# Self-attention of the last layer: 32 instead of 16 or 17 rows and columns for each head's slot in TensorE

**Trace summary.** One profiled execution on the slowest core, in us unless ns is written; L12 is line 12 of the kernel. 1 busy time (PEld: TensorE's weight loads), 2 busy tenths in 40 slices (PEclk: granted clock), 3 DMA queues, 4 the chain that ended last, 5 costly groups with the idle time before them and its releaser, 6 DMA issues. The chain is left out here.

```text
span 11243.7 us, 126895 instructions
## 1 busy us (share of the span) xinstructions
PE 8554.5 (76%) x40906; PEld 5937.8 (53%) x40906; DVE 5118.7 (46%) x17384; ACT 3270.9 (29%) x7332; POOL 3252.6 (29%) x3153
## 2 busy tenths in 40 slices
PE   7855555555569999999999972866667689998864
PEld 4634444444447777777777751555555533333532
DVE  4644444444433333333334347155455445553566
ACT  2222222222223333333333332123333222221212
POOL 0067777777730000000000006036666500000000
PEclk9877777777779999999999986968888867776976
DMA  2067777777730000000000001048988700000000
GB/s 67 9 184 203 203 203 203 203 203 203 203 114 4 4 3 4 4 3 4 4 3 4 4 1 68 3 103 178 174 180 183 157 1 1 1 1 22 18 11 15
DMA packets 310944, 887.71 MB, mean 79 GB/s; under 512 B 53586, under 2 KB 110550, under 8 KB 309091
## 3 DMA queue, kind: packets, MB, share of 16 engines
q0 software_dynamic: 245760, 805.50, 28.6%
q1 hardware_dynamic: 64964, 79.70, 2.2%
HBM read 870.70 MB, written 14.29 MB: 79 GB/s over the span
## 5 line engine op out<-in xcount | busy, mean ns | idle before, releaser
L949 PE MATMUL L0e_o_ps<-L0e_ring,L0e_diag 128*128 128x256 f32 x4096 | 1413.3, 520 | 1108.5 <-ACT L0e_diag L897 1108.5
L738 POOL DMA_INDIRECT L0e_ring<-in_L_table,L0e_idx x2048 | 2025.5, 989 | 648.5 <-issue 606.0
L949 PEld LDWEIGHTS L0e_o_ps<-L0e_ring,L0e_diag 128*128 128x128 f32 x4096 | 1090.3, 272 | 1439.8 <-ACT L0e_diag L897 1147.6
L836 DVE CUSTOM_DVE_ANT_0 L0e_ring<-L0e_ring,L0e_hn 128x256 f32<-128x256 f32 x2048 | 731.9, 421 | 1337.8 <-DMA L0e_ring<-in_L_table,L0e_idx 1333.0
L1280 PEld LDWEIGHTS L1a_misc_ps<-L1a_V,L1a_PT 128*128 128x128 f32 (+1 forms) x9216 | 1129.6, 195 | 264.0 <-issue 214.3
L738 POOL DMA_INDIRECT L2e_ring<-in_L_table,L2e_idx x1024 | 1001.1, 978 | 500.9 <-issue 298.7
L1280 PE MATMUL L1a_misc_ps<-L1a_V,L1a_PT 128*128 128x64 f32 (+1 forms) x9216 | 1115.3, 276 | 38.4 <-ACT L1a_PT L1517 38.4
L1236 PE MATMUL L1a_s_ps<-L1a_kT,L1a_qT 128*128 128x512 f32 x2048 | 1012.4, 617 | 0.0
L1587 POOL TENSOR_TENSOR x_res<-x_res,L1n_rows 128x256 f32 x32 | 27.5, 896 | 3399.1 <-DVE L1n_rows L1568 3399.1
L949 PE MATMUL L2e_o_ps<-L2e_ring,L2e_diag 128*128 128x256 f32 x2048 | 563.7, 437 | 465.4 <-ACT L2e_diag L897 464.9
L1462 ACT ACTIVATE L1a_E<-L1a_s_ps,L1a_nmax 128x1101 f32<-128x1101 f32 x512 | 604.5, 1181 | 959.5 <-DVE L1a_nmax L1374 959.5
(11 more groups left out here) (490 smaller groups left out, 12606.4 us busy)
## 6 DMA issues: line engine op xcount, KB each, us to landing
L0e_ring<-in_L_table,L0e_idx POOLq DMA_INDIRECT x2048, 3.7
L1m_task<-in_L_tasks SPq DMA_DIRECT2D x8, 2048.0 KB, 7.5
L2e_ring<-in_L_table,L2e_idx POOLq DMA_INDIRECT x1024, 6.9
L0x_n_dram<-L0p_Nst SPq DMA_DIRECT2D x16, 308.0 KB
L3x_n_dram<-L3p_Nst SPq DMA_DIRECT2D x16, 308.0 KB
L0x_N<-L0x_n_dram SPq DMA_DIRECT2D x4, 1152.0 KB, 9.3
L3x_N<-L3x_n_dram SPq DMA_DIRECT2D x4, 1152.0 KB, 9.1
x_res<-in_x SPq DMA_DIRECT2D x1, 4096.0 KB
```

What stands on the lines that cost most here:

```text
L738: pool.indirect_dma_start(ring[:, (c % RC) * K + i, :], None, table, bass.IndirectOffsetOnAxis(ap=idx[u][:, e:e + 1], axis=0)).then_inc(ga ...
L836: tr = dve.tensor_tensor_reduce(down, down, hn[u][:, :], 1.0, 0.0, ALU.mult, ALU.add, dot[:, e:e + 1])
L949: mm = pe.matmul(o_ps[u][:, :], diag[:, c % 2, i, :], ring[:, (c % RC) * K + i, D:2 * D], start=(c == 0 and i == 0), stop=(c == NC - 1 and ...
```

**Timings so far.**

| | before |
|---|---|
| median of 3 runs (lowest to highest) | 11245.41 us (11238.26 to 11259.15) |
| profiled execution: its own time, its span | 11245.45 us, 11243.7 us |
| mean granted TensorE clock over the span | 0.833 |
| PE busy | 8554.5 us (76%), 40906 matmuls |
| DVE busy | 5118.7 us (46%) |
| ACT busy | 3270.9 us (29%) |
| POOL busy | 3252.6 us (29%) |

**Reference program.**

```python
def _mha(xq, xk, xv, Wq, bq, Wk, bk, Wv, bv, Wo, bo, causal):
    q = jnp.einsum('bsd,hde->bhse', xq, Wq) + bq[None, :, None, :]
    k = jnp.einsum('bsd,hde->bhse', xk, Wk) + bk[None, :, None, :]
    v = jnp.einsum('bsd,hde->bhse', xv, Wv) + bv[None, :, None, :]
    scale = 1.0 / jnp.sqrt(jnp.asarray(HD, q.dtype))
    scores = jnp.einsum('bhqe,bhke->bhqk', q, k) * scale
    if causal:
        mask = jnp.tril(jnp.ones((q.shape[2], k.shape[2]), bool))
        scores = jnp.where(mask, scores, jnp.finfo(scores.dtype).min)
    w = jax.nn.softmax(scores, axis=-1)
    out = jnp.einsum('bhqk,bhke->bhqe', w, v)
    out = out.transpose(0, 2, 1, 3).reshape(out.shape[0], out.shape[2], D)
    return out @ Wo + bo
h = _mha(x, x, x, Wq1, bq1, Wk1, bk1, Wv1, bv1, Wo1, bo1, causal=True)
out = _mha(h, encoder_k, encoder_v, Wq2, bq2, Wk2, bk2, Wv2, bv2, Wo2, bo2, causal=False)
```

**Change tried.** Three matmul forms of a slot are widened: both score passes take all 32 partitions of a slot as rows, and V gets 32 columns for each head, of which the 16th (counted from 0) is one and the last 15 are zero.

```diff
--- before.py
+++ after.py
@@ -1988,7 +1988,7 @@
     NH, HD, SLOT, HG = 16, 16, 32, 4
     NG = NH // HG
     NB_ = B * NG
-    VC = HD + 1
+    VC = SLOT
     QB = 512
     scale = HD ** -0.5
     steps = [(0, k) for k in range(4)] + [(1, k) for k in range(8)]
@@ -2109,7 +2109,8 @@
         def _(pool):
             for u in range(2):
                 pool.memset(mxs[u][:, :, :], 0.0)
-                pool.memset(V[u][:, :, :, HD:VC], 1.0)
+                pool.memset(V[u][:, :, :, HD:HD + 1], 1.0)
+                pool.memset(V[u][:, :, :, HD + 1:VC], 0.0)
             pool.memset(pm[:, :, :, :], MASKED)
             pool.memset(cmask[:, :, :], 0.0)
             pool.drain()
@@ -2131,7 +2132,7 @@
                 k = steps[s][1]
                 q0, w = span(s)
                 for j in range(HG):
-                    r = slice(j * SLOT, j * SLOT + HD + 1)
+                    r = slice(j * SLOT, (j + 1) * SLOT)
                     mm = pe.matmul(s_ps[:, j, 0:w], kT[n % 3][r, k * P:(k + 1) * P], qT[n % 3][r, q0:q0 + w],
                                    start=True, stop=True)
                 mm.then_inc(s_ready, 1)
@@ -2162,7 +2163,7 @@
                     pe.wait_ge(item_done, at["Q", n, 1] + 1)
                 for h in range(2):
                     j = 2 * pair + h
-                    r = slice(j * SLOT, j * SLOT + HD)
+                    r = slice(j * SLOT, (j + 1) * SLOT)
                     mm = pe.matmul(a_ps[:, h, 0:z - a], qT[n % 3][r, i * P:(i + 1) * P], kT[n % 3][r, a:z],
                                    start=True, stop=True)
                 mm.then_inc(a_ready, 1)
```

**Outcome.** Change in run time: -1.3%.

The kernel after took 11101.07 us (median of 4 runs, 11091.77 to 11103.31), the kernel before 11241.83 us in the same comparison (4 runs, 11234.55 to 11259.15): a ratio of 0.9871, 95% interval 0.9854 to 0.9888. On another chip the ratio was 0.9865 (0.9847 to 0.9883). That is about 1.3% faster. The prediction was 11150 us with a range of 11085 to 11255.

A forecast was written before the change was run, and what follows sets the result against it. TensorE was taken to bound the last layer's self-attention, busy 1040.88 of 1125 us. Three quarters of 607 us at the lower clock turning warm, at 22% less time, would save 100 us: 11150 us, range 11085 to 11255.

The forecast's parts named there:

- TensorE sets the pace in this stage: Last layer's self-attention: TensorE busy 1040.88 of 1125 us, against 551.73 us for VectorE and 327.63 us for ScalarE.
- Being busy was not enough for the higher clock: In one 30 us stretch TensorE was busy for 29.12 us and yet its clock stayed at 0.50.
- The sign from which the prediction took its cause: TensorE's clock was said to rise by the end of four matmuls with all 128 rows and columns, taking 3.78 us.
- Half-filled slots keep the clock down: TensorE matmuls filling 16 or 17 rows or columns of each slot keep the clock low; filled ones hold it up longer.
- The size: Warm takes 22% less time; all 607 us at the lower clock turned warm gives 133 us, three quarters 100 us.
- The cost of wider loads of V is small: V's weight loads, 32 columns instead of 17: about 12 ns more for each of 1536, 18 us if unhidden; most is hidden.
- The slots work side by side: Eight value matmuls took 1.91 us at the lower clock, against 3.4 us one after the other; fuller slots add nothing there.
- The rival: Clock goes by slots in use, unchanged; wider V loads and fill cost time: 11267 us. Chance of over 0.2% slower: 0.08.

**Why the prediction was right, and where its steps were off.**

The kernel got faster by 1.3%, 141 us, because the two score passes take 32 rows of each 32-row slot instead of 16 or 17, though the added rows add only products that are zero, and TensorE then keeps its 2.4 GHz clock for longer. With both score passes widened and V left alone the kernel took 0.9859 of the time before (0.9843 to 0.9876), the same as with the whole change, and the mean granted clock in the stretch of the heads rose from 0.73 to 0.88.

- **TensorE sets the pace in this stage: right.** It was busy for 1040.88 of the 1125 us in which heads are processed, and when it got faster this stretch got 114 us shorter, with VectorE and ScalarE busy for as long as before. They held it back only in part, as the waits below show.
- **Being busy was not enough for the higher clock: right.** Before, a stretch with TensorE busy for 29.12 of 30 us stayed at 0.50, and one with 28.24 of 30 us was at 1.00. The Trainium skill, in "TensorE: Matmul & The Clock Gate", section "What's actually happening", has the clock set by how busy the engine has recently been. By busy time alone this would not have come out here: after the change TensorE is busy for a smaller share of the stretch (89% instead of 93%) and at a higher clock. So the measurement decides, and how many rows the matmuls take belongs to it.
- **The sign from which the prediction took its cause: misread in time.** It said that the clock rose by the end of four matmuls with all 128 rows and columns. Those four ended at 9126.4 us, all of them at the lower clock; it was 0.50 up to 9127.0 us and 1.00 from 9127.5 us, in score matmuls of 17 rows. One such rise would not show a cause in any case; the kernels with other widths do.
- **Half-filled slots keep the clock down: right for rows, wrong for columns.** The prediction named 16 or 17 rows or columns together. Widening the score pass for the exponentials alone gave 0.9936, widening the row-maximum pass alone 0.9935, widening V from 17 to 32 columns alone 0.9991 (0.9982 to 1.0001) at a clock of 0.74. The product with V takes all 128 rows in either form. With 24 rows and columns instead of 32 the ratio was 0.9942, somewhat under half of the gain.
- **The size: right in sum, by two terms that were off in opposite directions.** The forecast let three quarters of the 607 us at the lower clock turn to the higher one; it was 60%, 607 to 243 us. And it let warm work take 22% less time than cold, from one pair of 30 us stretches with different work in them; some 365 us of cold time (time at the lower clock) became about 250 us, 31% less, as the stretch got shorter by 114 us in all. The product was 100 us in the forecast and 114 us by the two traces; that it came so near is luck in part. Other widths nearly agree on this price: with only the score pass for the exponentials widened about 353 us were cold and the stretch was 87 us shorter than before, with both score passes about 241 us and 120 us shorter, so 0.33 to 0.34 us for each microsecond of cold time removed, against 0.31 here.
- **Why not half: waits in part, and short matmuls.** At twice the clock, work that is bound by the clock alone would take half the time: 365 us would have become 182 us. The stretch got shorter by 114 us, 68 us less than that, and TensorE's busy time in it fell by 143 us. So 29 us of the 68 are added idle time: TensorE itself waits longer for the other engines. The waits of its matmuls in the stretch of the heads (engine and line waited for, us in total, times, longest), first in the kernel before, then in the kernel after:

```profile
PE L3a_a_ps L2166 <- DVE L3a_pm L2246: 31.0, 55, 1.3
PE L3a_a_ps L2166 <- DVE L3a_pm L2249: 29.3, 48, 1.1
PE L3a_s_ps L2135 <- ACT L3a_ET L2346: 21.5, 23, 2.2
...
PE L3a_a_ps L2167 <- DVE L3a_pm L2250: 49.5, 75, 1.3
PE L3a_a_ps L2167 <- DVE L3a_pm L2247: 33.7, 64, 1.3
PE L3a_s_ps L2136 <- ACT L3a_ET L2347: 28.2, 25, 2.2
```

  That is 29.6 us more of waits for the row maxima and the exponentials. The other 39 us are in the busy time. Short matmuls gain less than half from the higher clock, as four row-maximum matmuls of 128 columns show in the kernel before (start, duration of the four; the first at the lower clock, the second at the higher):

```profile
9507.62 0.80 PE L2166 MATMUL L3a_a_ps<-L3a_kT,L3a_qT 16*128 16x128 f32 x4 [0.40 <-DVE L3a_pm L2249]
9222.31 0.49 PE L2166 MATMUL L3a_a_ps<-L3a_kT,L3a_qT 16*128 16x128 f32 x4 [0.61 <-DVE L3a_pm L2249]
```

  They gain 39%; four of 512 columns, which went from 2.08 to 1.13 us, gain 46%. Whether that makes up all of the 39 us was not worked out.
- **The cost of wider loads of V is small: right.** Each load went from 97 to 109 ns, as estimated, at most 18 us in all. In the ratios no cost of it shows: 0.9991 for that part alone. With both score passes widened the stretch of the heads took 1005.3 us with narrow V and 1011.4 us with wide V on the same chip, one execution of each, so a cost of some 6 us is possible.
- **The slots work side by side: right, by a sum that was too small.** The prediction set 1.91 us for eight value matmuls against 3.4 us one after the other, at one column for each cycle. Four matmuls of as many columns over the whole array took 3.78 us at the same clock, so eight would take 7.6 us, and four slots side by side a quarter of that, 1.9 us. Nothing in the forecast hung on it.
- **The whole moved more than the stage.** The two profiled executions differ by 142 us and the stage by 117 us. All that runs ahead of the stage, unchanged code, took 21.5 us less. Over the eight profiled executions of all kernels, with the same code there, the stage began between 8908.3 and 8972.5 us, and the latest start is that of the kernel before; the layer-1 attention alone varied between 3292.5 and 3318.3 us. So differences of this size arise there by themselves. Whether all of the 25 us is such chance stays open; the stage alone is 1.0% of the time, a little under the interval of the ratio (1.12% to 1.46%).

The rival, that the clock goes by which slots are in use and not by how much of them, would have given no gain. It falls with the score passes, which used the same slots before and after: widening the rows of either one alone took over 0.6% off the time. That the widened matmuls are quicker in themselves is excluded too: at equal clock eight score matmuls of 384 columns took 1.66 us (lower) or 0.93 us (higher) with 17 rows and with 32, and instructions that nobody touched became shorter on average, value matmuls of 512 columns from 771 to 696 ns, where only the score passes were widened.

**What to carry to other kernels.**

Where TensorE is busy nearly all the time and its granted clock is still low, look at the rows of its matmuls: here narrow matmuls side by side, of 16 or 17 rows in each slot, left it at 1.2 GHz for about half of the stage. If the slots are padded anyway and the padding is zero in at least one operand, let the matmuls take the whole slot; it cost nothing at equal clock here and gave 1.3% of the kernel, 10% of the stage. Fill rows first: filling columns of the weights did nothing here, in a product that took all 128 rows already. The gain was not half of the cold time removed, but about a third, as short matmuls gain less and the other engines come up next.

**What was unexpected in the hardware.**

Rows that add nothing but zeros count for the clock: with 15 more rows in each slot for the exponentials and 16 more for the row maxima its mean went from 0.73 to 0.88. In the first all added rows are zero in both operands; in the second one of them is a one in `kT` against a zero in `qT`. Columns of zeros in V did not raise it (0.74), although in the product with V they fill as large a part of the array as the rows do in the pass for the exponentials. Whether it is the rows of the weight load or those of the streamed operand that count was not tried; the runs always widened both.
